# The keys for the row maxima dealt by GpSimd inside the attention instead of in the projections, and the query stacks set to one during the projections

## The chip, the cores and the metric

One core of a Trainium2 chip runs the whole program. The metric is the device time of one execution in microseconds, the median of several runs.

## What is computed

Two pre-norm transformer layers over 4096 tokens of width 256. The change touches only the first one's attention, in which each head is 16 wide (the whole 4096 tokens are one batch, unlike the sizes written in the module):

```
def _L0_attn_ref(x, Wq, bq, Wk, bk, Wv, bv, Wo, bo):
    q = _split_heads(x @ Wq.T + bq)          # 16 heads of 16
    k = _split_heads(x @ Wk.T + bk)
    v = _split_heads(x @ Wv.T + bv)
    scores = jnp.einsum('hbnd,hbmd->hbnm', k, q) * SCALE
    attn = jax.nn.softmax(scores, axis=-1)
    out = jnp.einsum('hbnm,hbmd->hbnd', attn, v)
    out = jnp.moveaxis(out, 0, 2).reshape(x.shape[0], x.shape[1], DIM)
    return out @ Wo.T + bo
...
x = x + _L0_attn_ref(_layernorm(x, axis=-1), ...)
```

The softmax of a row n (a key) runs over all 4096 queries m, so the row's maximum is needed before its exponentials.

## The kernel before

The program is a row of phases with a barrier between them: `setup_phase` (weights), `qkv0_phase` (projections of layer 0), `attention_phase`, `ffn0_phase`, three phases of layer 1, `moe_phase`. Each engine has its own instruction stream; the streams meet at semaphores written by hand. DMAs are issued from two queues: SP's, where nearly everything goes, and POOL's, for the attention's results.

**`qkv0_phase`** goes over 8 blocks of 512 tokens. PE projects queries (c = 0, 1) and keys (c = 2, 3), ACT (`high`, L461) and DVE (`low`, L541) split each result into a coarse and a fine float part (`parts`), and SP stores them to DRAM (`QS`, `KS`). The layer norm of the next block runs in between on the same engines; its last step on DVE is `ln_lo` (L176), for which PE waits. POOL has three jobs for each block: `fine_parts` of c = 1 (bf16 thirds `fine_q`), then `deal` for c = 2 and 3, then `fine_parts` of c = 3 (`fine_k`). `deal` writes a copy of the key parts in another order of columns (column q*4+i goes to i*128+q), which SP stores to DRAM as `KAD`. The phase ends when all the stores have landed.

**`attention_phase`** works on two heads at a time (a pair, e = 0, 1) in 8 pairs of 8 blocks of 512 keys: 64 steps. For each block PE first makes all the scores once as tiles `A` (`unit_a`, L781, from the dealt keys `KA` and the query stack `QST`), from which DVE takes the maxima (L894, one instruction for two tiles, 32 for a block, then `neg`, L901). POOL splits the negated maxima (`shift_parts`, NM and NF), and SP puts them as extra rows into the key stacks `KST` and `KF`. Two steps later PE makes the scores again, now shifted (`unit_s` L794 from `KST`, `unit_fine` L802 from `KF` and `QF`), ACT takes the exponential (L871), and PE multiplies with the values (L814, from `VH`). PE's stream is written out by hand: in the step of block t it interleaves `A` of block t+1 (and, from its 11th of 16 rounds on, of block t+2) with the second scores of block t.

The loads are SP's. At the start of step t SP waits until PE has made the second scores of block t-1 and then issues `load_k` for block t+3: 6 DMAs into `KA` from `KAD`, 6 into `KST` from `KS`, 6 into `KF`. In the first step of a pair it goes on with `load_q` for the next pair: 6 DMAs of 256 KB into `QST` and 6 of 64 KB into `QF`. Rows 48 and up of the query stacks must hold ones; DVE sets both stacks to one at the phase's start (L905, L906), and `rows_set` tells SP. PE, ACT, SP and POOL run their steps in hardware loops whose body is 16 steps (two pairs), so PE and ACT jump back after steps 15, 31 and 47.

Of the kernel before, what the change touches and what calls it, by code (L numbers as in the profile page):

```python
# [20 lines left out]
P = 128  # L21
# [293 lines left out]

def qkv0_phase(nc, d, K, V_all):

    with ExitStack() as ctx:  # L320
# [7 lines left out]
        fine = [{1: sb(f"fine_q{s}", [P, FINE, OB], BF16), 3: sb(f"fine_k{s}", [P, FINE, TB], BF16)} for s in range(2)]  # L328
        dealt = [sb(f"dealt{s}", [P, KC, PARTS, TB], F32R) for s in range(2)]
        qk_bias = sb("qk_bias", [P, 4], F32)  # L330
# [10 lines left out]
        summed, fine_ready, rest_ready, pool_passed = (sem(n) for n in ("summed", "fine_ready", "rest_ready", "pool_passed"))  # L341
        dealt_ready, dealt_stored = sem("dealt_ready"), [sem(f"dealt_stored{s}") for s in range(2)]
        ln = LayerNorm("ln0", nc, sb, sem, K["ones"], [xT], xT_ready, ln_ps[:, 0, :], ln_ps[:, 1, :], 2)
# [5 lines left out]
        with nc.Block() as block:  # L349
            @block.sync  # L350
            def _(sp):
# [7 lines left out]
                def blocks(half, i, slot, following):  # L359
# [5 lines left out]
                    for c in range(4):  # L365
# [26 lines left out]
                for s in range(2):  # L392
                    sp.wait_ge(qk_stored[s], count(16 * 4 * NB // 2))
                    sp.wait_ge(fine_stored[s], count(16 * 2 * NB // 2))
                    sp.wait_ge(dealt_stored[s], count(16 * KC * NB // 2))

# [48 lines left out]
            def _(act):  # L445
# [6 lines left out]
                def high(half, i, slot, c):  # L452
                    act.wait_ge(qk_done, count(i * 4 + (c + 1)))
                    act.wait_ge(qk_stored[slot], count(half * 64))
                    if c == 1:
                        act.wait_ge(summed, count(i * 2 + 1))
                    if c >= 2:
                        act.wait_ge(dealt_ready, count((i * KC + (c - 1)) * PARTS))
# [28 lines left out]
            def _(pool):  # L487
# [29 lines left out]

                def deal(half, i, slot, c):
                    pool.wait_ge(low_ready, count(i * 4 + (c + 1)))
                    pool.wait_ge(dealt_stored[slot], count(half * 32))  # L520
                    alone(pool, pool_passed)
                    for j in range(PARTS):
                        nc.gpsimd.tensor_copy(dealt[slot][:, c - 2, j, :].bitcast(F32).rearrange("p (i q) -> p i q", i=TT),
                                              parts[slot][:, c, j, :].bitcast(F32).rearrange("p (q i) -> p i q", i=TT)
                                              ).then_inc(dealt_ready, 1)
# [125 lines left out]

def attention_phase(nc, d, K, V_all):

# [4 lines left out]
    with ExitStack() as ctx:  # L658
        sb = lambda n, s, t: ctx.enter_context(nc.sbuf_tensor(n, s, t))
        sem = ctx.enter_context(PhaseSemaphores(nc, "att"))  # L660
        ps = lambda n, s: ctx.enter_context(nc.psum_tensor(n, s, F32))
        QST = sb("QST", [P, 2, T], F32R)
        KST = sb("KST", [P, K_SLOTS, TB], F32R)
# [5 lines left out]
        KA = sb("KA", [P, K_SLOTS, TB], F32R)  # L669
        QF = sb("QF", [P, 2, T // 2], BF16)  # L670
        KF = sb("KF", [P, K_SLOTS, TB], BF16)
# [8 lines left out]
        k_loaded = [sem(f"k_loaded{i}") for i in range(K_SLOTS)]  # L680
        passed, rows_set, ones_set, vh_ready = (sem(n) for n in ("passed", "rows_set", "ones_set", "vh_ready"))
        ahead_moved = sem("ahead_moved")
# [3 lines left out]
        neg_ready, neg_high, neg_low = sem("neg_ready"), sem("neg_high"), sem("neg_low")  # L686
        neg_fine, neg_left = sem("neg_fine"), sem("neg_left")
        shift_loaded = [sem(f"shift_loaded{i}") for i in range(2)]
        o_stored = sem("o_stored", from_zero=True)
        Q_LOAD = 16 * (2 * len(K_PARTS) + len(FINE_K))  # L690
        K_LOAD = 16 * (4 * len(K_PARTS) + len(FINE_K))
        SHIFT = 16 * (2 * PARTS + FINE)
# [13 lines left out]
        with nc.Block() as block:  # L706
            @block.sync
            def _(sp):
# [47 lines left out]
                load_k(0, 0)  # L756
                sp.wait_ge(rows_set, count(2))
# [4 lines left out]
                sp.wait_ge(rows_set, count(4))  # L762
                with sp.Fori(0, HPAIRS // 2 - 1) as two:
# [12 lines left out]
            def _(pe):  # L776
# [42 lines left out]
                def step(two, hp, nb):  # L819
                    t = number(two, hp, nb)  # L820
                    for q in range(2, MC + 2, 2):
# [4 lines left out]
                        if u == 0:  # L826
                            block = hp * NB + nb + ahead
                            pe.wait_ge(k_loaded[a_nb % K_SLOTS], count((two * 4 + (block // K_SLOTS + 1)) * K_LOAD))
                            if a_nb == 0:
# [17 lines left out]

                pe.wait_ge(rows_set, count(2))
                pe.wait_ge(q_loaded[0], count(Q_LOAD))
                pe.wait_ge(k_loaded[0], count(K_LOAD))  # L850
                for u in range(MC):
                    units_a(0, u, 0, 0)
                pe.wait_ge(k_loaded[1], count(K_LOAD))
                for u in range(LEAD):
# [35 lines left out]
            def _(dve):  # L890
# [25 lines left out]
            def _(pool):  # L916
                def values_of(pair, slot):
                    for e in range(2):
                        nc.gpsimd.tensor_copy(VH[:, slot, e, :, 0:HD],
                                              V_all[:, :, bass.ds(pair * HD + e * P, HD)]).then_inc(vh_ready, 1)  # L920

                def shift_parts(b, par):
# [17 lines left out]

                def step(t, pair, hp, nb, next_pair):
                    if next_pair is not None:
# [18 lines left out]
                nc.gpsimd.memset(VH[:, :, :, :, HD:2 * HD], 1.0).then_inc(ones_set, 1)  # L961
                pool.wait_ge(ones_set, count(1))
                values_of(0, 0)
                shift_parts(0, 0)
                with pool.Fori(0, HPAIRS // 2 - 1) as two:
                    for hp in range(2):
                        for nb in range(NB):
                            step(number(two, hp, nb), two * 2 + hp, hp, nb, two * 2 + (hp + 1) if nb == 0 else None)
                for hp in range(2):
                    pair = HPAIRS - 2 + hp  # L970
                    for nb in range(NB):
                        step(pair * NB + nb, pair, hp, nb, pair + 1 if nb == 0 and hp == 0 else None)

# [1119 lines left out]
def scratch(nc):  # L2093
    t = lambda n, s, dt: nc.dram_tensor(n, s, dt).ap()
    return {"X0T": t("X0T", (D, T), F32), "QS": t("QS", (PARTS, D, T), F32),
            "KS": t("KS", (PARTS, D, T), F32), "QFD": t("QFD", (FINE, P, T // 2), BF16), "KAD": t("KAD", (PARTS, D, T), F32), "KFD": t("KFD", (FINE, P, T), BF16), "NUM": t("NUM", (D, T), F32), "DEN": t("DEN", (D, T), F32),
            "X2T": t("X2T", (D, T), F32), "X3T": t("X3T", (D, T), F32),
# [5 lines left out]
def program(nc, d):  # L2103
    d = {**d, **scratch(nc)}
    with ExitStack() as ctx:
# [8 lines left out]
        with ExitStack() as weights:  # L2114
# [5 lines left out]
            with ExitStack() as att:  # L2120
                V_all = att.enter_context(nc.sbuf_tensor("V_all", [P, MC, D], F32))
                qkv0_phase(nc, d, K, V_all)
                attention_phase(nc, d, K, V_all)
            ffn0_phase(nc, d, K)
# [30 lines left out]
```

## Time and profile before

| | us |
|---|---|
| median of 3 runs (4844.75 to 4852.0) | 4845.29 |
| the profiled execution, its own time | 4846.32 |
| its span, first to last instruction | 4844.7 |
| end of POOL's last projection work / start of the attention | 197.4 / 202.3 |
| first score tile A on PE | 228.2 |
| 64 steps of attention | about 2,500 |

The stages follow one another, so a step that gets shorter in one of them shortens the whole, unless a later wait takes it back. PE is busy for 93% of the span, and in the attention nearly always.

### The profile page before, as it was taken

The page shows a single profiled execution, that of the slowest core. Times are in us where ns is not written, and L with a number is a line of the kernel's source. Part 1 is how long each engine was busy: PE and PEld are TensorE (multiplying, and loading weights), DVE is VectorE, ACT ScalarE, POOL GpSimd, SP SyncE. Part 2 cuts the span into 40 slices and gives each one's busy share as a digit, 9 for nine tenths or more (in the row PEclk, how much of TensorE's full clock was granted, in tenths as well). Part 3 has the DMA queues.
Part 4 walks back from the last instruction along what each step waited for, and adds up shares of the span by engine and source line. Part 5 has one row for each costly group of instructions (what it writes and reads, how often), then busy time and mean ns, then how long its engine had stood idle before and what let it go on. Part 6 is the DMA issues. An engine that isn't in the chain of part 4 may idle for free. (4 is left out here: it accounts for less than half of the span.)

```text
span 4844.7 us, 107645 instructions
## 1 busy us (share of the span) xinstructions
PE 4509.8 (93%) x36227; PEld 2729.0 (56%) x36227; DVE 3645.8 (75%) x3699; ACT 3157.8 (65%) x5605; POOL 541.7 (11%) x1382
## 2 busy tenths in 40 slices
PE   6599999999999999999999969999885799999999
PEld 4344444444444444444444447777654478888887
DVE  4599999899999999999999956555355554444444
ACT  3158888788888888888888834444464454444444
POOL 4501111111111111111111100000000000000000
PEclk8789999999999999999999979999998899999999
DMA  5611110200202012012122220010001300000000
GB/s 174 190 29 21 24 28 18 34 18 18 34 18 34 19 21 35 18 31 65 39 56 45 44 88 28 25 35 9 27 17 48 123 14 9 13 13 13 13 4 14
DMA packets 217985, 182.41 MB, mean 38 GB/s; under 512 B 128032, under 2 KB 167632, under 8 KB 216448
## 3 DMA queue, kind: packets, MB, share of 16 engines
q1 hardware_dynamic: 201152, 167.99, 14.0%
q0 software_dynamic: 16384, 8.42, 0.7%
q8 instruction: 283, 4.64, 0.4%
q14 instruction: 166, 1.36, 0.1%
HBM read 120.47 MB, written 71.89 MB: 40 GB/s over the span
## 5 line engine op out<-in xcount | busy, mean ns | idle before, releaser
L894 DVE TENSOR_REDUCE PM<-A 128x2 f32<-128x1024 f32 x2092 | 2457.2, 1220 | 97.3 <-PE A L781 64.9
L871 ACT ACTIVATE PR<-SB 128x512 f32<-128x512 f32 x4100 | 2121.1, 603 | 367.2 <-PE SB L794 354.6
L814 PE MATMUL PV<-PR,VH 128*32 128x256 f32 x16384 | 1293.4, 387 | 3.5 <-issue 3.5
L781 PE MATMUL A<-QST,KA 48*128 48x512 f32 x4184 | 1196.4, 476 | 67.0 <-DMA QF<-QFD 40.8
L814 PEld LDWEIGHTS PV<-PR,VH 128*32 128x32 f32 x16384 | 433.2, 110 | 557.9 <-issue 367.0
L781 PEld LDWEIGHTS A<-QST,KA 48*128 48x128 f32 x4184 | 428.7, 187 | 525.1 <-issue 457.8
L794 PE MATMUL SB<-KST,QST 50*128 50x512 f32 x3075 | 689.8, 411 | 5.1 <-ACT PR L871 4.6
L794 PEld LDWEIGHTS SB<-KST,QST 50*128 50x128 f32 x3075 | 387.9, 187 | 213.3 <-ACT PR L871 209.3
L2045 DVE TENSOR_TENSOR m_h_lo<-m_h_full,m_h_hi 128x512 fp32r<-128x512 f32 x320 | 221.6, 693 | 276.5 <-ACT m_h_hi L1945 276.2
L802 PE MATMUL SB<-KF,QF 99*32 99x512 bf16 x4100 | 414.9, 384 | 1.2 <-ACT PR L871 1.2
L1939 ACT ACTIVATE m_h_full<-m_h,constants 128x512 f32<-128x512 f32 x320 | 219.6, 686 | 255.4 <-PE m_h L69 254.2
L1945 ACT CAST m_h_hi<-m_h_full 128x512 fp32r<-128x512 f32 x320 | 198.6, 621 | 249.9 <-DVE m_h_full L2042 247.9
L2042 DVE TENSOR_TENSOR m_h_full<-m_h_full,m_c 128x512 f32<-128x512 f32 x256 | 175.0, 684 | 217.8 <-ACT m_h_full L1939 190.3
L1247 DVE SCALAR_TENSOR_TENSOR chosen<-gate_out,h_ps 128x512 f32<-128x512 f32 x128 | 87.1, 681 | 182.1 <-PE h_ps L69 181.7
L953 POOL DMA_DIRECT2D NUM<-OS x256 | 126.7, 495 | 864.1 <-ACT OS L882 800.6
L1186 ACT ACTIVATE h_full<-chosen,constants 128x512 f32<-128x512 f32 x128 | 92.3, 721 | 198.4 <-DVE chosen L1247 198.4
L67 PE MATMUL m_h<-ln_hi,moe_w_hi 128*128 128x512 f32 x512 | 209.0, 408 | 0.0
L67 PE MATMUL m_y<-m_h_hi,moe_w_hi 128*128 128x512 f32 x512 | 201.5, 393 | 1.8 <-DVE m_h_lo L2045 1.8
L68 PE MATMUL m_h<-ln_lo,moe_w_hi 128*128 128x512 f32 x512 | 202.6, 396 | 0.0
L69 PE MATMUL m_h<-ln_hi,moe_w_lo 128*128 128x512 f32 x512 | 202.1, 395 | 0.0
L68 PE MATMUL m_y<-m_h_lo,moe_w_hi 128*128 128x512 f32 x512 | 202.0, 394 | 0.0
L69 PE MATMUL m_y<-m_h_hi,moe_w_lo 128*128 128x512 f32 x512 | 199.7, 390 | 0.0
(280 smaller groups left out, 5503.6 us busy)
## 6 DMA issues: line engine op xcount, KB each, us to landing
QST<-QS SPq DMA_DIRECT2D x54, 256.0 KB, 9.0
KA<-KAD SPq DMA_DIRECT2D x402, 32.0 KB, 1.8
KST<-KS SPq DMA_DIRECT2D x402, 32.0 KB, 1.9
QS<-parts SPq DMA_DIRECT2D x16, 512.0 KB, 5.6
KS<-parts SPq DMA_DIRECT2D x16, 512.0 KB, 4.7
KAD<-dealt SPq DMA_DIRECT2D x16, 512.0 KB, 3.3
m_x<-X3T SPq DMA_DIRECT2D x16, 512.0 KB, 3.8
moe_w_lo<-W SPq DMA_DIRECT2D x16, 512.0 KB, 10.0
```

Of the source, the lines that this page charges most:

```text
L67: nc.tensor.matmul(out, w[0], x[0], start=first, stop=False)
L68: nc.tensor.matmul(out, w[0], x[1], start=False, stop=False)
L69: return nc.tensor.matmul(out, w[1], x[0], start=False, stop=last)
L781: return nc.tensor.matmul(A[:, u % 2 * 2 + e, :], keys, QST[rows, slot, j * TB:(j + 1) * TB], start=True, stop=True)
L794: nc.tensor.matmul(SB[:, s_bank(v), :], QST[rows, slot, c * P:(c + 1) * P], KST[rows, nb % K_SLOTS, :], start=True, stop=True).then_inc(s_ ...
L802: mm = nc.tensor.matmul(SB[r * 2 * HD:(r + 1) * 2 * HD, s_bank(v), :], QF[0:FINE_ROWS, slot, at:at + 2 * HD], KF[0:FINE_ROWS, nb % K_SLOTS ...
L814: mm = nc.tensor.matmul(PV[at:at + 2 * HD, 0:HB], VH[:, slot, e, c, :], PR[:, (2 * c + e) % P_SLOTS, b * HB:(b + 1) * HB], start=(c == 0), ...
L871: nc.scalar.activation(PR[:, v % P_SLOTS, :], SB[:, s_bank(v), :], ACT.Exp, scale=SCALE).then_inc(s_free, 1)
L894: nc.vector.tensor_reduce(PM[:, par, :, i, j:j + 1], A[:, u % 2 * 2:u % 2 * 2 + 2, :], AX.X, ALU.max).then_inc(a_free, 1)
L1939: nc.scalar.activation(h_full[:, c % RING, :], h_ps[:, c % 2, :], ACT.Silu, bias=bias).then_inc(full_ready, 1)
L1945: nc.scalar.copy(h[0][:, c % RING, :], h_full[:, c % RING, :]).then_inc(hi_ready, 1)
L2045: nc.vector.tensor_tensor(h[1][:, c % RING, :], h_full[:, c % RING, :], h[0][:, c % RING, :].bitcast(F32), ALU.subtract).then_inc(lo_ready, 1)
```

## The change

- `deal` is gone from `qkv0_phase`, with its buffers, SP's 16 stores into `KAD`, and ACT's and SP's waits on it.
- In the attention SP no longer loads `KA`. POOL makes `KA` from `KST` itself, by two copies (48 rows of 512 columns each, one for each head of the pair) in the same order of columns. It does so for block t+2 at the start of its step t, once the block's loads have landed, and for blocks 0 and 1 at the phase's start. PE waits for `ka_ready` instead of the loads.
- `QST` and `QF` are now allocated around both phases, and POOL sets them to one at the start of `qkv0_phase`. DVE's four memsets and the waits on `rows_set` are gone.

```diff
 qkv0_phase
-                    for k in range(KC):
-                        sp.wait_ge(dealt_ready, count(((i + 2) * KC + (k + 1)) * PARTS))
-                        alone(sp, passed)
-                        sp.dma_start(d["KAD"].rearrange("j (k p) n -> p k j n", p=P)[:, k, :, ds(i, TB)],
-                                     dealt[slot][:, k, :, :].bitcast(F32)).then_inc(dealt_stored[slot], 16)
...
                 def blocks(half, i, slot, following):
                     fine_parts(half, i, slot, 0, 1)
-                    deal(half, i, slot, 2)
-                    deal(half, i, slot, 3)
                     fine_parts(half, i, slot, 1, 3)
 
                 pool.sem_inc(summed, 4)
-                pool.sem_inc(dealt_ready, 2 * KC * PARTS)
+                nc.gpsimd.memset(QF[:, :, :], 1.0)
+                nc.gpsimd.memset(QST[:, :, :].bitcast(F32), 1.0)
...
 attention_phase
                 def load_k(pair, nb):
                     cols, ready = slice(nb * TB, (nb + 1) * TB), k_loaded[nb % K_SLOTS]
-                    load_stack(KA[:, nb % K_SLOTS, :], "KAD", K_PARTS, pair, cols, ready)
...
-                for s in range(2):
-                    nc.vector.memset(QF[:, s, :], 1.0).then_inc(rows_set, 1)
-                    nc.vector.memset(QST[:, s, :].bitcast(F32), 1.0).then_inc(rows_set, 1)
...
+                def deal(b, slot):
+
+                    for e in range(2):
+                        rows = slice(e * HALF, e * HALF + STACK)
+                        nc.gpsimd.tensor_copy(KA[rows, slot, :].rearrange("p (i q) -> p i q", i=TT),
+                                              KST[rows, slot, :].rearrange("p (q i) -> p i q", i=TT)
+                                              ).then_inc(ka_ready, 1)
+                        pool.wait_ge(ka_ready, count(b * 2 + (e + 1)))
+                        alone(pool, passed)
...
-                def step(t, pair, hp, nb, next_pair):
+                def step(t, two, hp, nb, next_pair):
+                    pair = HPAIRS - 2 + hp if two is None else two * 2 + hp
+                    block = hp * NB + nb + 2
+                    turns = (HPAIRS // 2 - 1 if two is None else two) * 4 + (block // K_SLOTS + 1)
+                    pool.wait_ge(k_loaded[block % K_SLOTS], count(turns * K_LOAD))
+                    alone(pool, passed)
+                    deal(t + 2, block % K_SLOTS)
                     if next_pair is not None:
```

How the instructions move, on the two engines that matter. First POOL in one block of the projections (whole and rest are scratch), before:

```order
L514 REGISTER_ALU
L510 CAST fine_q<-rest 128x256
L519 REGISTER_ALU
L523 COPY dealt<-parts 128x512 x2
L519 REGISTER_ALU
L523 COPY dealt<-parts 128x512 x2
L502 ISA
L504 TENSOR_TENSOR whole<-parts 128x512
```

and after:

```order
L504 REGISTER_ALU
L500 CAST fine_q<-rest 128x256
L490 REGISTER_ALU
L492 ISA
L494 TENSOR_TENSOR whole<-parts 128x512
```

The four copies between the last `fine_q` and the first `fine_k` operation are gone. Now POOL in the attention, from one step's DMAs into the next, after (before, no `KA` row stood there):

```order
L940 DMA NUM<-OS 16x256
L940 DMA DEN<-OS 16x256
L943 REGISTER_ALU
L897 COPY KA<-KST 48x512
L900 ISA
L897 COPY KA<-KST 48x512
```

The two copies come behind the stores of the previous step and ahead of the split of the maxima. SP at the start of the attention (16 rows a DMA), before:

```order
L713 DMA KA<-KAD 16x512 x6
L713 DMA KST<-KS 16x512 x6
L718 DMA KF<-KFD 16x512 x6
L713 DMA QST<-QS 16x4096 x6
L718 DMA QF<-QFD 16x2048 x6
```

and after:

```order
L692 DMA KST<-KS 16x512 x6
L697 DMA KF<-KFD 16x512 x6
L692 DMA QST<-QS 16x4096 x6
L697 DMA QF<-QFD 16x2048 x6
```

Ahead of every load of the query stack there are now 12 DMAs instead of 18.

## Rows read from the trace of the kernel before

**Rows 1.** Attention steps, windows: length, then busy (count) by engine, clock, DMA share, GB/s.
```profile
657.75:696.13 38.38, 38.38 (x435) 18.20 (x432) 37.56 (x33) 33.25 (x66) 5.19 (x15) 1.00 0.10 19
617.71:657.75 40.04, 38.82 (x435) 18.58 (x435) 38.20 (x34) 33.56 (x66) 5.20 (x16) 1.00 0.09 18
1249.21:1289.46 40.25, 38.78 (x435) 18.55 (x435) 38.17 (x34) 33.54 (x66) 5.20 (x15) 1.00 0.09 18
889.11:940.70 51.59, 45.40 (x434) 21.80 (x432) 37.86 (x33) 33.59 (x65) 6.36 (x18) 0.83 0.36 53
1520.87:1565.27 44.40, 41.24 (x435) 19.77 (x432) 37.65 (x33) 33.47 (x66) 6.36 (x17) 0.92 0.43 62
2145.47:2191.15 45.68, 41.80 (x435) 20.14 (x432) 37.67 (x33) 33.59 (x66) 6.36 (x17) 0.93 0.42 59
```
**Rows 2.** Timeline of POOL: the last projection block and the attention's first instruction.
```profile
183.35 0.74 POOL L504 TENSOR_TENSOR whole<-parts 128x256 f32<-128x256 f32 x1 [0.27 <-POOL fine_k L510]
...
187.24 4.16 POOL L523 COPY dealt<-parts 128x512 f32<-128x512 f32 x4
191.36 1.26 POOL L504 TENSOR_TENSOR whole<-parts 128x512 f32<-128x512 f32 x1
...
196.81 0.61 POOL L510 CAST fine_k<-rest 128x512 bf16<-128x512 f32 x1 [0.17 <-POOL rest L513]
202.41 1.80 POOL L961 MEMSET VH<- 128x2048 f32 x1 [5.00 <-POOLq L100]
```
**Rows 3.** Timeline of DVE in the projections: ln_lo alone, then beside POOL's copies.
```profile
45.08 1.23 DVE L176 TENSOR_TENSOR ln_lo<-ln_xc,ln_hi 128x1024 fp32r<-128x1024 f32 x1 [1.11 <-ACT ln_hi L190]
...
156.71 1.92 DVE L176 TENSOR_TENSOR ln_lo<-ln_xc,ln_hi 128x1024 fp32r<-128x1024 f32 x1 [0.45 <-ACT ln_hi L190]
```
**Rows 4.** Timeline of SP at the start of the attention, then in step 8.
```profile
202.25 2.69 SPq L713 DMA_DIRECT2D KA<-KAD  x6
...
590.18 3.11 SPq L713 DMA_DIRECT2D KA<-KAD  x6
...
599.93 2.75 SPq L713 DMA_DIRECT2D QST<-QS  x6
```
**Rows 5.** Timeline of PE: starts that followed an idle time.
```profile
228.19 1.22 PE L781 MATMUL A<-QST,KA 48*128 48x512 f32 x4 [40.83 <-DMA QF<-QFD]
...
618.92 0.49 PE L794 MATMUL SB<-KST,QST 50*128 50x512 f32 x1 [1.39 <-ACT PR L871]
...
905.93 0.80 PE L781 MATMUL A<-QST,KA 48*128 48x512 f32 x2 [3.37 <-issue]
...
927.24 0.41 PE L814 MATMUL PV<-PR,VH 128*32 128x256 f32 x2 [2.82 <-issue]
```
**Rows 6.** DMA queues in 596.8 to 598.2 (packets, MB, share of 16 engines).
```profile
q8 instruction: 1, 0.02, 3.9%
```
**Rows 7.** The same in 598.2 to 614, when QST and QF load.
```profile
q1 hardware_dynamic: 360, 1.75, 88.0%
q0 software_dynamic: 66, 0.03, 0.8%
```
**Rows 8.** The same in 614 to 617.
```profile
q8 instruction: 1, 0.02, 3.1%
```
**Rows 9.** One line's instructions each: ns min/median/max, first and last start.
```profile
L894 DVE TENSOR_REDUCE PM<-A x2092: 1211/1217/1229, 229.0 to 2782.3; 128x2 f32<-128x1024 f32 x191
...
L919 POOL COPY VH<-V_all x16: 607/609/613, 204.3 to 2167.4; 128x512 f32 x12, 128x512 f32<-128x512 f32 x4
...
L523 POOL COPY dealt<-parts x32: 1083/1116/2127, 59.3 to 190.3; 128x512 f32<-128x512 f32 x32
```
**Rows 10.** Timeline of POOL in step 8, and at the jump back in step 16.
```profile
600.84 1.16 POOL L919 COPY VH<-V_all 128x512 f32 x2 [2.44 <-DMA DEN<-OS]
617.71 0.19 POOL L925 CAST NM<-neg 128x8 fp32r<-128x8 f32 x1 [15.70 <-DVE neg L901]
...
913.71 1.16 POOL L919 COPY VH<-V_all 128x512 f32 x2 [5.49 <-PE PV L814]
```

More of the change, by code:

```diff
@@ L313, with qkv0_phase @@
 OB = TB // 2
-def qkv0_phase(nc, d, K, V_all):
+def qkv0_phase(nc, d, K, V_all, QST, QF):
     with ExitStack() as ctx:
@@ L328, in qkv0_phase @@
         fine = [{1: sb(f"fine_q{s}", [P, FINE, OB], BF16), 3: sb(f"fine_k{s}", [P, FINE, TB], BF16)} for s in range(2)]
-        dealt = [sb(f"dealt{s}", [P, KC, PARTS, TB], F32R) for s in range(2)]
         qk_bias = sb("qk_bias", [P, 4], F32)
@@ L341, in qkv0_phase @@
         summed, fine_ready, rest_ready, pool_passed = (sem(n) for n in ("summed", "fine_ready", "rest_ready", "pool_passed"))
-        dealt_ready, dealt_stored = sem("dealt_ready"), [sem(f"dealt_stored{s}") for s in range(2)]
         ln = LayerNorm("ln0", nc, sb, sem, K["ones"], [xT], xT_ready, ln_ps[:, 0, :], ln_ps[:, 1, :], 2)
@@ L516, in fine_parts @@
                             left = rest[j]
[L518 to L525, printed above, removed]
                 def blocks(half, i, slot, following):
                     fine_parts(half, i, slot, 0, 1)
-                    deal(half, i, slot, 2)
-                    deal(half, i, slot, 3)
                     fine_parts(half, i, slot, 1, 3)
                 pool.sem_inc(summed, 4)
-                pool.sem_inc(dealt_ready, 2 * KC * PARTS)
+                nc.gpsimd.memset(QF[:, :, :], 1.0)
+                nc.gpsimd.memset(QST[:, :, :].bitcast(F32), 1.0)
                 overlapped(pool, blocks)
@@ L649, in constant_loads, with attention_phase @@
     return loads
-def attention_phase(nc, d, K, V_all):
+def attention_phase(nc, d, K, V_all, QST, QF):
     with ExitStack() as ctx:
@@ L661, in attention_phase @@
         ps = lambda n, s: ctx.enter_context(nc.psum_tensor(n, s, F32))
-        QST = sb("QST", [P, 2, T], F32R)
         KST = sb("KST", [P, K_SLOTS, TB], F32R)
@@ L680, in attention_phase @@
         k_loaded = [sem(f"k_loaded{i}") for i in range(K_SLOTS)]
-        passed, rows_set, ones_set, vh_ready = (sem(n) for n in ("passed", "rows_set", "ones_set", "vh_ready"))
+        passed, ones_set, vh_ready = (sem(n) for n in ("passed", "ones_set", "vh_ready"))
         ahead_moved = sem("ahead_moved")
@@ L687, in attention_phase @@
         neg_fine, neg_left = sem("neg_fine"), sem("neg_left")
+        ka_ready = sem("ka_ready")
         shift_loaded = [sem(f"shift_loaded{i}") for i in range(2)]
@@ L690, in attention_phase @@
         Q_LOAD = 16 * (2 * len(K_PARTS) + len(FINE_K))
-        K_LOAD = 16 * (4 * len(K_PARTS) + len(FINE_K))
+        K_LOAD = 16 * (2 * len(K_PARTS) + len(FINE_K))
         SHIFT = 16 * (2 * PARTS + FINE)
@@ L756, in _ @@
                 load_k(0, 0)
-                sp.wait_ge(rows_set, count(2))
                 load_q(0, 0)
@@ L826, in step @@
                         if u == 0:
-                            block = hp * NB + nb + ahead
-                            pe.wait_ge(k_loaded[a_nb % K_SLOTS], count((two * 4 + (block // K_SLOTS + 1)) * K_LOAD))
+                            pe.wait_ge(ka_ready, count((t + (ahead + 1)) * 2))
                             if a_nb == 0:
@@ L846, in step @@
                         values(t, q - 1, hp)
-                pe.wait_ge(rows_set, count(2))
                 pe.wait_ge(q_loaded[0], count(Q_LOAD))
-                pe.wait_ge(k_loaded[0], count(K_LOAD))
+                pe.wait_ge(ka_ready, count(2))
                 for u in range(MC):
                     units_a(0, u, 0, 0)
-                pe.wait_ge(k_loaded[1], count(K_LOAD))
+                pe.wait_ge(ka_ready, count(4))
                 for u in range(LEAD):
@@ L962, in _ @@
                 pool.wait_ge(ones_set, count(1))
+                for b in range(2):
+                    pool.wait_ge(k_loaded[b], count(K_LOAD))
+                    deal(b, b)
                 values_of(0, 0)
@@ L967, in _ @@
                         for nb in range(NB):
-                            step(number(two, hp, nb), two * 2 + hp, hp, nb, two * 2 + (hp + 1) if nb == 0 else None)
+                            step(number(two, hp, nb), two, hp, nb, two * 2 + (hp + 1) if nb == 0 else None)
                 for hp in range(2):
@@ L971, in _ @@
                     for nb in range(NB):
-                        step(pair * NB + nb, pair, hp, nb, pair + 1 if nb == 0 and hp == 0 else None)
+                        step(pair * NB + nb, None, hp, nb, pair + 1 if nb == 0 and hp == 0 else None)
 class WeightCut:
@@ L2120, in program @@
             with ExitStack() as att:
-                V_all = att.enter_context(nc.sbuf_tensor("V_all", [P, MC, D], F32))
-                qkv0_phase(nc, d, K, V_all)
-                attention_phase(nc, d, K, V_all)
+                asb = lambda n, s, t: att.enter_context(nc.sbuf_tensor(n, s, t))
+                V_all = asb("V_all", [P, MC, D], F32)
+                QST, QF = asb("QST", [P, 2, T], F32R), asb("QF", [P, 2, T // 2], BF16)
+                qkv0_phase(nc, d, K, V_all, QST, QF)
+                attention_phase(nc, d, K, V_all, QST, QF)
             ffn0_phase(nc, d, K)
```

7 lines of the change are left out of this document (1 added, 6 removed).

## The prediction

> **What bounds the kernel now.** I read the attention first, since it holds half of the time: the windows by step. In a plain step of 38.38 us PE is busy for all of it, DVE for 37.56 and POOL for 5.19 [rows 1]. PE is the bound there, DVE has 0.8 us to spare, POOL far more. So a microsecond on POOL in the attention is free unless PE waits for it, and a saving in SP's queue is worth something only where a transfer is late. I then looked for steps longer than the plain one, and for the seams between the phases.
>
> Three kinds of longer steps stand out, all in the 40 us after a load of the query stack [rows 1]. (a) The first step of a pair inside the loop body: 40.04 us, 1.7 more. There are three alike, of which two are shown; the fourth such step, outside the loop, has only 0.4. (b) The step after the jump back at step 16: 51.59. (c) The ones at steps 32 and 48: 44.40 and 45.68. The timeline of PE says what ended the idle time [rows 5]: at 905.93 "issue" after 3.37 us, the jump itself; at 927.24 once more "issue", 2.82 us, in the middle of the stream; at 618.92 an ACT that PE had itself kept waiting. The clock of step 16 is 0.83 against 1.00, so the pause is followed by PE at its lower level.
>
> The DMA queues explain the second pause. An instruction packet of 16 KB passes in 596.8 to 598.2 [rows 6]. From 598.2 to 614, while QST and QF come in, the data queues hold 88% of the engines' time and not one instruction packet passes [rows 7]. The next one is in 614 to 617 [rows 8], and 618.92 is where PE had to pause. I read this as instructions queued behind the query stack: PE lives on what it has, and runs dry if the load ends too late.
>
> **The change part by part.**
>
> *Projections, inside.* POOL loses four copies a block (32 instructions, 1.12 us median [rows 9]), but PE waits for DVE's `ln_lo` there and not for POOL. What of POOL touches that chain is a clash: `ln_lo` takes 1.23 us alone and 1.92 when POOL copies [rows 3]. The 0.69 could go. But at that moment POOL will now run its sum of the two parts in place of the copy (1.26 us at 191.36 against 4.16/4 = 1.04 for a copy [rows 2]), so the clash may stay. The bounds are 7 x 0.69 = 4.8 us gained and, if DVE has to sit out the whole longer instruction, about 7 x 0.2 = 1.4 lost. I take 1 lost, since the row nearest to it is a clash, only with a somewhat longer partner.
>
> The Trainium skill bears on this (SBUF — State Buffer, Who interferes with whom): a VectorE instruction with two SBUF inputs shuts out, or is shut out by, a GpSimd instruction that reads SBUF, for the whole instruction. 1.92 fits a wait for the first copy plus 1.23. By that rule the sum of the parts locks as the copy does, and the term is a loss of 1; by the row alone it could as well be zero.
>
> *Projections, start.* POOL now sets 8192 + 4096 elements a partition to one. Its own row is 1.80 us for 2048 floats [rows 2], so 7.2 us for QST and 1.8 to 3.6 for QF. Its first work needs projected parts, and those come only after the first `ln_lo`, which ends at 46.3 [rows 3], while the phase begins at about 21. So I cost this at nothing; without that cover it would be 11 us.
>
> *Projections, end.* This is a plain gain. In the last block POOL starts `fine_q` at 183.35, copies from 187.24 for 4.16 us, and ends `fine_k` at 197.42; the attention's first POOL instruction follows at 202.41 [rows 2]. Nothing else is at work by then that the phase's end waits for. Without the copies the end is 4.2 us earlier, and `fine_q` starts some 0.3 earlier, because the block before no longer pushes it. With the lost 1 of above: **-3.5 us**.
>
> *Attention, start.* PE's first A waits for QF, 228.19 [rows 5]. SP's six KA DMAs take 2.69 us from 202.25 on [rows 4], all ahead of it: **-2.7 us**. DVE's memsets ended in time before and are no term. The new copies for block 0 need only KST and KF, issued ahead of the query stack; two copies and their waits, about 2.5 us, lie under that. For block 1 there are 37 us.
>
> *Attention, steps.* Each gets two copies on POOL. The price lies between 0.61 (the copy of VH) and 2.13 (the worst dealt copy); I take 1.1, the dealt copy's median, since it is the same order of columns [rows 9]: 2.4 us a step with waits. The place: POOL is free at 600.84 in step 8 and next needed at 617.71, when the maxima are ready [rows 10]. That leaves 14 us, and PE asks for the new keys at about the same moment. Nothing on the path: **0**. In the other direction, do copies slow DVE's maxima, which have only 0.8 us to spare? 2092 of them lie between 1211 and 1229 ns, the ones beside 16 copies of VH among them [rows 9]. No.
>
> *Attention, loads of the query stack.* SP reaches QST earlier by one group of six DMAs: 3.11 us in step 8, 2.69 at the start [rows 4]. The load therefore ends 3 us earlier against PE's stream, and the blocked instructions come 3 us earlier. The pauses that came from it were 1.39 us in step 8 and 2.82 in step 16 [rows 5], and step 48's is shorter still by its length. All are shorter than 3. So the three steps of 40 us lose 1.7 each, **-5.0**. Step 32 had no second pause and is the pattern for the other two: 51.59 and 45.68 go to 44.40, **-7.2 and -1.3**. Bounds: nothing of it (-0), all of it (-13.5).
>
> *Sum:* -3.5 - 2.7 - 5.0 - 8.5 = -19.7. From the profiled execution's own 4846.3 that is 4826.6; the median of the runs lies 1.0 under the profiled one, so **4826**.
>
> **The rivals.**
>
> A (the above), 4826: chance 0.50.
>
> B, only the seams gain: the pauses don't come from the load's end but from its length, and shift with it. For it: the length is unchanged, 1.9 MB, and PE fetches at fixed places of its stream, so a fetch that got in ahead of the load (step 32) can now be the blocked one. The gains of steps 16 and 48 may then only change places. 4846.3 - 6.2 - 1 = 4839. The Trainium skill would have it so (Runtime: NRT & Kernel Launch, Instruction fetch mechanics): it calls the refill of a straight stream mostly hidden and a taken branch the costly case, and the branches stay. The row at 618.92, no branch, speaks against it. Chance 0.27.
>
> C, slower: the load starts 3 us earlier and catches the fetch before. The packet of 596.8 to 598.2 [rows 6] lies 2.8 us ahead of QST's issue at 599.93 [rows 4]; moved by 3.1, the issue is at 596.8, level with it. If that packet has to wait for the load's end, at about 613, PE runs dry some 9 us before. With the low clock behind it (a pause of 2.82 cost 7.2) that is 13 us, three or four times: -6 - 5 - 8 + 45, about 4872. It decides once the packet misses by about 1 us; against it, in step 32 a packet got through just after the load began. Chance 0.10.
>
> D, slower: the copies hold up DVE's maxima after all. 64 x (2.2 - 0.8) = 90 us, about 4917. [rows 9] is against it: 0.03.
>
> E, a late key block at the jumps. POOL jumps back too; at step 16 its VH copy came 5.49 us after the last one ended instead of 2.44 [rows 10], so it fetched as well, at the edge of the load. With the load 3 us earlier POOL's fetch may wait for its end, 12 us later, near 923. The keys would be ready near 928, and PE asks for them 27 us after 905.93, at 932. It just fits; if not, 4 us each at two jumps: 4834. Chance 0.10.
>
> **How the numbers follow.** A measurement of this kernel tells 0.2%, 9.7 us, from no change: below 4835.6 is faster, above 4855 slower. A is faster (0.49 of 0.50), B mostly the same (0.06 faster, 0.20 same, 0.01 slower), E half and half, C and D slower. Together faster 0.60, same 0.26, slower 0.14. The likeliest case's own range is 4821 to 4832: 5 us either way for the clash on `ln_lo` and for whether a pause is wholly gone. The range for 8 in 10 takes in B and E, and leaves out C and D and a little below: 4820 to 4847.
>
> **What would show it.** In the profile after: POOL's last projection work ends near 193 and the attention's first POOL instruction is near 198; PE's first A is near 222; the plain step is still 38.4 to 38.7; DVE's maxima still 1217 ns; POOL's copies near 1.1 us; PE never waits for KA; steps 8, 24 and 40 go from 40 to 38.4, and steps 16, 32, 48 are all near 44.4. I am wrong if those six steps keep or grow their extra (B or C), if `ln_lo` or the maxima take longer (D), or if PE's A waits for a POOL copy (E).

## The result: 7 us faster, under half of what was forecast

The changed kernel takes 4840.19 us (median of 14 runs, 4836.76 to 4844.95) against 4847.61 for the kernel before on the same chips: ratio 0.9984, 95% interval 0.9976 to 0.9992. The profiled execution took 4839.0 with a span of 4837.4. The forecast was 4826, a gain of 19.7, with 4820 to 4847 as its range; the profiled pair shows 7.3. A gain of 0.16% lies inside the 0.2% that the prediction called no change. The time itself is what rival B gave, 4839, and that is luck for the most part: B had the seams gain 6 to 7 us and the plain steps nothing, while the seams together gained nothing here and the plain steps 4.6.

By stage, from the two profiles (a minus is a gain):

| | before | after | forecast | measured |
|---|---|---|---|---|
| end of POOL's last projection work | 197.4 | 200.7 | -3.5 | +3.2 |
| from the attention's first POOL instruction to PE's first A | 25.8 | 22.7 | -2.7 | -3.1 |
| first full step | 43.54 | 41.78 | 0 | -1.8 |
| steps 8, 24, 40, 56 | 159.4 | 154.9 | -5.0 | -4.6 |
| the three steps after a jump | 141.7 | 141.0 | -8.5 | -0.7 |
| what is left | | | 0 | -0.3 |

The end of the projections, windows of the two seams first. The timeline of POOL after, answering to [rows 2]:

```profile
194.60 1.26 POOL L494 TENSOR_TENSOR whole<-parts 128x512 f32<-128x512 f32 x1 [0.27 <-POOL fine_q L500]
...
200.05 0.61 POOL L500 CAST fine_k<-rest 128x512 bf16<-128x512 f32 x1 [0.17 <-POOL rest L503]
205.62 1.80 POOL L948 MEMSET VH<- 128x2048 f32 x1 [4.96 <-POOLq L100]
212.26 1.07 POOL L897 CAST KA<-KST 48x512 fp32r<-48x512 f32 x1 [4.83 <-DMA KF<-KFD]
213.49 1.08 POOL L897 CAST KA<-KST 48x512 fp32r<-48x512 f32 x1 [0.17 <-POOL KA L897]
```

The attention's first instruction on POOL is at 205.62, 3.2 us later than before, where the forecast had it about four earlier. The keys wait for KF (4.83) and are dealt long before PE needs them. SP and PE at the start, answering to the first parts of [rows 4] and [rows 5]:

```profile
205.46 2.68 SPq L692 DMA_DIRECT2D KST<-KS  x6
...
210.95 2.73 SPq L692 DMA_DIRECT2D QST<-QS  x6
```

```profile
228.33 1.22 PE L757 MATMUL A<-QST,KA 48*128 48x512 f32 x4 [33.59 <-DMA QF<-QFD]
```

The query stack is issued 5.5 us after the phase's start and not 8.3, and PE's first A follows 22.7 us after POOL's first instruction. Those 3 us came as worked out (2.4 in a second profile of each kernel). The attention's steps, in the windows of [rows 1] (length, busy time by engine, clock):

```profile
654.89:693.27 38.38, 38.38 (x435) 18.16 (x432) 37.58 (x33) 33.32 (x66) 7.48 (x17) 1.00 0.07 13
616.17:654.89 38.72, 38.66 (x435) 18.32 (x432) 37.96 (x34) 33.40 (x66) 7.49 (x17) 1.00 0.07 13
886.13:933.80 47.67, 41.86 (x435) 20.07 (x432) 37.65 (x33) 33.70 (x66) 8.65 (x19) 0.93 0.39 54
1512.18:1559.42 47.24, 43.30 (x435) 20.76 (x432) 37.75 (x33) 33.71 (x66) 8.66 (x20) 0.89 0.39 54
2137.77:2183.85 46.08, 41.45 (x435) 20.00 (x432) 37.66 (x33) 33.59 (x66) 8.67 (x20) 0.93 0.38 55
```

The plain step is 38.38 again, with POOL at 7.48 instead of 5.19. The step of 40.04 is now 38.72, which is plain too: in both kernels every second step takes 38.4 us and the others 38.7. The three behind a jump are 47.67, 47.24 and 46.08, where I expected 44.4 for all. The new copies and DVE's maxima, one line's instructions each, answering to [rows 9]:

```profile
L897 POOL CAST KA<-KST x132: 1070/1126/1267, 212.3 to 2745.3; 48x512 fp32r<-48x512 f32 x132
...
L868 DVE TENSOR_REDUCE PM<-A x2092: 1215/1218/1229, 229.2 to 2774.7; 128x2 f32<-128x1024 f32 x191
```

The copies take 1126 ns (forecast 1.1 us) and DVE's maxima are untouched by 132 of them: rival D is out. PE's waits ahead of `A` are for QF, for DVE's maxima and "issue", never for a copy, so E is out too.

The projections give the first miss away. The timelines of DVE and POOL, answering to [rows 3], and PE's starts behind the same `ln_lo`:

```profile
163.24 2.17 DVE L176 TENSOR_TENSOR ln_lo<-ln_xc,ln_hi 128x1024 fp32r<-128x1024 f32 x1 [0.45 <-ACT ln_hi L190]
```

```profile
163.06 1.27 POOL L494 TENSOR_TENSOR whole<-parts 128x512 f32<-128x512 f32 x1 [4.31 <-DVE parts L521]
```

```profile
86.04 0.79 PE L67 MATMUL qk_ps<-ln_hi,wt_hi 128*128 128x512 f32 x1 [3.69 <-DVE ln_lo L176]
86.63 0.63 PE L68 MATMUL qk_ps<-ln_lo,wt_hi 128*128 128x512 f32 x1
...
106.09 0.79 PE L67 MATMUL qk_ps<-ln_hi,wt_hi 128*128 128x512 f32 x1 [3.70 <-DVE ln_lo L176]
...
126.43 0.79 PE L67 MATMUL qk_ps<-ln_hi,wt_hi 128*128 128x512 f32 x1 [3.69 <-DVE ln_lo L176]
```

POOL's sum starts 0.18 us ahead of `ln_lo`, which then takes 2.17 us; beside the copy it took 1.92. That is 0.25 us a block. By the Trainium skill (SBUF — State Buffer, Who interferes with whom) a VectorE instruction with two SBUF inputs contends with a GpSimd one that reads SBUF. The trace agrees: `ln_lo` took 0.94 us more than its 1.23 alone, and the sum had 1.09 left to run when it began. But PE's pause grows with it from 3.45 to 3.70, and its first products behind the pause take 0.79 and 0.63 us, its lower clock, in all three places shown. In the kernel before the same line reads:

```profile
85.65 0.79 PE L67 MATMUL qk_ps<-ln_hi,wt_hi 128*128 128x512 f32 x1 [3.44 <-DVE ln_lo L176]
...
104.13 0.49 PE L67 MATMUL qk_ps<-ln_hi,wt_hi 128*128 128x512 f32 x1 [3.45 <-DVE ln_lo L176]
...
121.51 0.49 PE L67 MATMUL qk_ps<-ln_hi,wt_hi 128*128 128x512 f32 x1 [3.72 <-DVE ln_lo L176]
```

Here two of three come back at 0.49, the upper clock, and the last of them even behind a pause of 3.72. Of the seven products in this place, behind the second to the eighth `ln_lo`, four came back low before, and six after. The stretch from `ln_lo`'s end to the next block's mean subtraction, which is PE's first product and the mean, was 28.45 us in sum before, and is 35.4 after. There are six such stretches, behind the second to the seventh `ln_lo` (the recorded expectations speak of seven); with the one behind the first they sum to 34.2 and 41.0.

### The profile page after: what moved, and what is told of

It is laid out like the page before. It is cut to its first block and busy times, and to the rows that moved or that the text cites. A ratio compares the mean times of both kernels' runs of the same rounds, so it can differ in the third digit from the quotient of the medians.

```text
span 4837.4 us, 107214 instructions
## 1 busy us (share of the span) xinstructions
PE 4511.4 (93%) x36227; PEld 2730.4 (56%) x36227; DVE 3635.5 (75%) x3695; ACT 3158.7 (65%) x5605; POOL 667.6 (14%) x1484
## 5 line engine op out<-in xcount | busy, mean ns | idle before, releaser
L1816 POOL CAST pick_pair<-pick 128x128 fp32r<-128x128 f32 x256 | 84.9, 332 | 950.6 <-PE m_c L1842 948.7
## 6 DMA issues: line engine op xcount, KB each, us to landing
moe_w_lo<-W SPq DMA_DIRECT2D x16, 512.0 KB, 10.4
```

## The experiments

S is the theory that the projections lost time by the longer clash and the lower clock after PE's pause; M, its rival, that the memsets moved to POOL are behind the loss; T, that the query stack's load holds PE's instructions back. The times are medians; the kernel before was measured beside each set of runs, at 4843.9 to 4848.1, and the ratios are to it. The changed kernel's own ratio is 0.9984 (0.9976 to 0.9992). "Stretches" are the six of the last paragraph, from the one profile of each run.

**A second profile of each kernel.** No edit.

> The kernel before once more, for a second profile. Theory S: the seven stretches sum to 27 to 29 us, PE's pauses 3.45. Theory T: steps 8, 24 and 40 at 40.0 to 40.3 us again, and the three jumps at 44 to 52 with no fixed pattern. If the stretches sum to 35, or the steps of 40 us are gone, the difference between the two kernels was a difference between executions.

> The changed kernel once more. Theory S: the stretches sum to 35 to 36 us, pauses 3.70, POOL's last projection work ends at 200 to 202. Theory T: no step of 40 us outside the jumps, each jump step 46 to 49. Stretches near 28 would say that the loss in the projections is luck.

Measured in the profiles: before, stretches 27.4, jumps 46.07, 42.76 and 43.36, steps 8, 24, 40 and 56 at 39.7 to 43.0, 4837.9 us. After, stretches 35.8, jumps 50.13, 47.47 and 48.58, no other long step, 4847.0 us. So the two profiled executions of one kernel differ by 8 us (29 runs of the kernel before lie between 4830.9 and 4860.3), and the two kernels may even stand the other way round. The projections' loss and the gain in steps 8, 24, 40 keep their side and are the kernels' own. At the jumps the changed kernel is worse in this pair, 146.2 against 132.2 us, and was level in the first. Three of the six jump steps lie outside what was expected (42.76 and 43.36 below it, 50.13 above).

**The four copies back** (stretches, first test of S).

```diff
                     fine_parts(half, i, slot, 0, 1)
+                    deal(half, i, slot, 2)
+                    deal(half, i, slot, 3)
                     fine_parts(half, i, slot, 1, 3)
```

> The changed kernel with POOL's four copies of the key parts put back into each block of the projections (into a scratch buffer, not stored). Theory S (what was lost in the projections is the clash on DVE's ln_lo, 2.17 us beside POOL's sum instead of 1.92 beside the copies, which lengthens PE's pause from 3.45 to 3.70 us and leaves PE at its lower clock after it in more blocks): ln_lo back to 1.92, PE's pause back to 3.45, the seven stretches from ln_lo's end to the next mean-subtraction sum to about 28 us instead of 35. The last copies come back too (+4.2), so POOL's last projection work ends at 197 to 198 and the whole is 2 to 3 us under the changed kernel, 4837. Rival M (the loss comes from the memsets or the new places in SBUF): the stretches stay at 35 us, and the whole is 4 us slower than the changed kernel, 4844.

Measured: 4836.66, ratio to the kernel before 0.9973 (0.9962 to 0.9985). `ln_lo` 1.90, pause 3.42, stretches 31.4: half of the way back to 28. The extra work lengthens the end of the phase by 4.9 us, and yet POOL's last projection work ends at 200.7 as in the changed kernel. The median is 3.5 us lower, but the intervals of the two ratios overlap, so the runs don't show a gain. The stretches moved the way S says and not the way M says; the size missed.

**`ln_lo` first.**

```diff
                     fine_parts(half, i, slot, 0, 1)
+                    if following:
+                        pool.wait_ge(ln.lo_ready, count(i + 2))
+                        alone(pool, pool_passed)
                     fine_parts(half, i, slot, 1, 3)
```

> The changed kernel, but POOL starts the bf16 thirds of the keys only when DVE's ln_lo of the next block is done. Theory S: ln_lo takes 1.23 us, PE's pause falls to 2.8 us, the stretches sum to 22 to 28 us, and the phase ends 10 us or more earlier (0.94 a block and 7 of clock): 4826 to 4833 in all. Rival M: ln_lo falls to 1.23 but the clock after the pause stays low, 7 x 0.94 = 6.6 us gained: 4834. If the wait itself costs (POOL is late for the next block's fine_q), no gain, 4840.

Measured: 4831.58, ratio 0.9966 (0.9953 to 0.9980), 8.6 us under the changed kernel. DVE and PE in one block, and POOL at the end:

```profile
101.53 1.23 DVE L176 TENSOR_TENSOR ln_lo<-ln_xc,ln_hi 128x1024 fp32r<-128x1024 f32 x1 [0.45 <-ACT ln_hi L190]
```

```profile
102.90 0.49 PE L67 MATMUL qk_ps<-ln_hi,wt_hi 128*128 128x512 f32 x1 [2.75 <-DVE ln_lo L176]
```

```profile
188.22 0.61 POOL L500 CAST fine_k<-rest 128x512 bf16<-128x512 f32 x1 [0.17 <-POOL rest L503]
193.76 1.81 POOL L951 MEMSET VH<- 128x2048 f32 x1 [4.93 <-POOLq L100]
```

`ln_lo` is back to 1.23 and PE's pause is 2.75; the stretches are 28.6, and the last projection work ends at 188.8. In the profile the blocks' shorter chain (7 x 0.94) and the stretches give about half of the gain each.

**DVE sets the query stacks.** The four memsets back on DVE at the attention's start.

> The changed kernel with the query stacks set to one by DVE at the start of the attention, as before, not by POOL in the projections. Theory S: no change in the projections; SP now reaches the query stack at 5.5 us and DVE's first pair of memsets ends 6.5 us after the phase's start, so it is 1 to 2 us later: 4841 to 4842. Rival M (POOL's memsets disturb the start of the projections): the phase ends up to 6 us earlier, 4835.

Measured: 4839.49, ratio 0.9983 (0.9972 to 0.9994), no difference from the changed kernel; stretches 35.7. Where the ones are written makes no difference, and M is out. PE's first A comes 24.3 us after POOL's first instruction, 1.6 and 0.9 later than in the two profiles of the changed kernel, about as expected.

**The query stack two loads at a time.**

```diff
...                 # load_q now takes the numbers of the DMAs to issue
-                    if nb == 0:
-                        load_q(following, 1 - hp)
+                    if 1 <= nb <= 6:
+                        load_q(following, 1 - hp, (nb - 1, nb + 5))
```

> The changed kernel, but the 12 DMAs of a query stack are issued two at a time in steps 1 to 6 of the pair, not all in step 0. Theory B2 (a block of 15 us of 8 KB packets holds instruction packets back for about 10 us wherever it begins, so the jumps at steps 16, 32 and 48 get a second pause): no second pause, the three steps after a jump take 44.4 or less instead of 47.7, 47.2 and 46.1, 8 us or more gained: 4832. Rival (the second pause belongs to the jump itself and not to the load): the three steps keep 46 to 48 us, 4840.

Measured: 4825.51, ratio 0.9954 (0.9937 to 0.9972), 14.7 us under the changed kernel. The windows of its three steps behind a jump:

```profile
888.25:931.07 42.82, 39.75 (x435) 18.89 (x432) 37.53 (x33) 33.49 (x66) 8.71 (x19) 0.96 0.07 14
1509.67:1552.22 42.55, 39.76 (x435) 18.87 (x432) 37.58 (x33) 33.47 (x66) 8.68 (x19) 0.96 0.08 14
2130.91:2173.87 42.96, 39.75 (x435) 18.73 (x432) 37.55 (x33) 33.49 (x66) 8.68 (x19) 0.96 0.07 13
```

No second pause; 42.8, 42.6 and 43.0 us. The first pause, the jump's own, stays (2.8 to 3.2 us). The load issued in one go was the cause of the second, and these three steps give 12.7 of the 14.7 us.

**KA last, on the kernel before.** Only the order in SP's queue.

```diff
                     if nb == 0:
                         load_q(following, 1 - hp)
+                    if nb + 3 < NB:
+                        load_ka(pair, nb + 3)
+                    else:
+                        load_ka(following, nb + 3 - NB)
...                 # load_ka is the six KA loads, taken out of load_k
```

> The kernel before, with nothing of the change, but in every step of the attention SP issues the six KA loads last, behind the query stack's, so that the query stack starts 3 us earlier. Theory T (the end of the load decides the pauses of steps 8, 24 and 40, its length those after the jumps): the three steps of 40.0 to 40.3 us become 38.4 to 38.7, 5 us gained, the three steps after a jump stay at 45 to 50 each; 4843 against 4848. Rival (the pauses vanished because 6 of 18 small loads are gone): the steps keep 40 us, no change. In the projections ln_lo is 1.92 and PE's pause 3.45 as before, and theory S wants the seven stretches below 32 us, a second sample of the kernel before.

Measured: 4840.00, ratio 0.9989 (0.9977 to 1.0002). In the profile steps 8, 24 and 40 are 38.7 to 38.8, the jumps 47.7, 46.5 and 45.6 with a second pause in all three, the stretches 27.4. With the KA traffic all there, the earlier start of the load alone takes the pauses of the plain steps away. The whole time is 6.7 us under the kernel before, but the interval of the ratio takes in no change, so the 5 us are shown by the profile and not by the runs.

**The query stack first,** 5.5 us earlier still, on the changed kernel.

> The changed kernel, but in the first step of a pair the query stack is loaded ahead of the key loads, 5.5 us earlier still. My rival C (a load that starts earlier catches the instruction packet before): steps 8, 24 and 40 show a pause of several us each and take 45 us or more, and the first fetch behind a jump is blocked too, steps of 50 us or more: 4860 or more. If a packet that is asked for at the load's begin gets through: steps 8, 24 and 40 stay at 38.4 to 38.7 and the jumps at 46 to 48, 4840.

Measured: 4864.20, ratio 1.0038 (1.0027 to 1.0049), 24 us slower than the changed kernel. PE in step 8 and at the first jump:

```profile
608.97 0.63 PE L790 MATMUL PV<-PR,VH 128*32 128x256 f32 x4 [1.75 <-issue]
```

```profile
911.47 0.80 PE L757 MATMUL A<-QST,KA 48*128 48x512 f32 x2 [8.04 <-issue]
```

Behind the jump PE now waits 8.04 us: the very first fetch is held back. The jump steps are 53.0, 50.4 and 53.8, the plain ones behind the load 40.1 to 40.8. My rival C was a real mechanism, with the wrong place: 5.5 us more were needed for it, and most of its price lies at the jumps. The plain steps at 40.1 to 40.8 are far from the 45 or more that I expected.

**The whole load in step 4.**

> The changed kernel, but the whole query stack (12 DMAs in one go) is loaded in step 4 of the pair, four steps away from the jump, not in step 0. Theory T (a load of 15 us holds the instructions back; PE's stock lasts over it in the middle of the stream if the load's begin is right, and does not last behind a jump): the steps after a jump take 42.5 to 43, steps 4, 12, 20 and so on 38.4 to 38.7, or up to 40.5 if the load's begin falls badly there: 4826 to 4832. Rival (a load of this length costs the same wherever it stands): steps 4, 12, 20 and so on grow by what the jumps lose, 4840.

Measured: 4837.52, ratio 0.9985 (0.9975 to 0.9996). The jumps fall to 43.9, 44.1 and 42.6 us, but steps 4, 20 and 36 grow to 40.6, 41.4 and 44.2. The jumps are 10.4 us shorter in sum than in the changed kernel's first profile, and steps 4, 20 and 36 are 11.0 us longer than plain ones. The sum is the rival's, and T's 4826 to 4832 is missed. But the rival's reason, the same cost wherever the load stands whole, fails too: the same whole load in steps 12, 28, 44 and 52 of this run leaves them at 38.4. So a whole load can hurt away from the jump as well: in the first pair of the loop's body it did, in the second it didn't.

**Spread, on the kernel before.**

> The kernel before, with the query stack's loads two at a time in steps 1 to 6 and nothing else. Theory T: steps 8, 24, 40 at 38.4 to 38.7 (5 us) and the three steps after a jump at 42.5 to 43 (13 us): 18 us gained, 4830. It is then 5 us slower than the same edit on the changed kernel, which is what the change is worth without the query stack's part: 2.7 us at the attention's start, 4.2 at the projections' end, less what the projections lose. If the change saves time in the steps in yet another way: more than 8 us between the two. Seven stretches below 32 us again by theory S.

Measured: 4830.36, ratio 0.9969 (0.9957 to 0.9981): 16 us gained, 4.9 us over the same edit on the changed kernel, as expected. Stretches 28.7. One jump step of the three stayed at 45.87, not with a second pause but with PE coming back at its lower clock.

**Both edits, on the changed kernel.**

> The changed kernel with both edits: the query stack's loads two at a time in steps 1 to 6, and POOL's bf16 thirds of the keys after ln_lo. If the two gains are independent (one lies in the projections, one at the jumps of the attention), they add: 4840 - 14.7 - 8.6 = 4817, phase end and steps after the jumps as in the two single runs (POOL's last projection work near 189, jumps 42.5 to 43). If the projections' gain of the single run was luck of the clock: 4825.

Measured: 4812.75, ratio 0.9936 (0.9918 to 0.9954). This is the best of the study, 27 us under the changed kernel and 34 under the kernel before, measured beside it (4846.73). The single gains, 8.6 and 14.7, would add to 4817; the 4 us below that are no more than the medians of the kernel before differ by. In its profile the last projection work ends at 184.5, the stretches are 25.4, the jumps 42.5, 42.5 and 42.8.

**Both edits, on the kernel before.** POOL's wait for `ln_lo` stands between its second and third copy.

> The kernel before with the same two edits as the best one so far: the query stack two loads at a time, and POOL's third and fourth key copy and the bf16 thirds after ln_lo. It tells what the change itself is worth once both side effects are out of the way: by the seams alone 4.2 us at the projections' end and 2.7 at the attention's start, so 4819 to 4820 against 4812.75; ln_lo 1.23 and PE's pause 2.75 in both. If POOL, with its longer block, is late for the next block here, the difference is larger, 10 us or more.

Measured: 4833.81, ratio 0.9976 (0.9966 to 0.9985), 21 us over the same on the changed kernel; I expected 7. In the profiles the end of the phase is 5.3 us longer than in the best run and the attention's start 2.7, which is the change's own worth; the stretches are 7.5 us longer and the jumps 6.7. Its `ln_lo` is 1.23 and its pause mostly 2.75, and yet the stretches are 32.9 and two jump steps 45.8, with PE back at its lower clock. This goes against S: without the clash the stretches are longer than the 28.7 of the run before with it. And pause length alone doesn't fix the clock: at 2.75 us of pause the stretches were 25.4, 28.6 and 32.9.

## Why the forecast was wrong, point by point

**Projections, inside: the failed term.** I had "I take 1 lost" for the clash. From the end of the first `ln_lo` to that of the last, the phase took 129.8 us before and 138.0 after: 8.2 lost, not 1. The clash itself cost 0.25 us a block, 1.7 in all, a little over my bound of 1.4. What I left out is the clock behind it. Stretches of the kernel with the copies: 28.5, 27.4, 27.4, 28.7 (two profiles of the kernel before, one with only SP's order changed, one with only the load spread). With the sum in their place: 35.4, 35.8, 35.7, 35.8, 35.8, 35.8. No overlap, about 7 us apart. [Rows 3] showed the clash; PE's timeline, which I had not put beside it, shows that the next product comes back at 0.49 or 0.79 us, and that was the larger price: 6 of 7 low in all six profiles with the sum beside `ln_lo`, 3 or 4 of 7 in the four others.

What sends PE back low is open. The two edits of the changed kernel that moved the clash (copies back, `ln_lo` first) lowered the stretches as S says, but the copies-back run still had 5 of 7 low with pauses of 3.42, and a like wait on the kernel before raised the stretches from 28.7 to 32.9, in one profile each. Nor is it the length of the single pause: in the four profiles with 3 or 4 low, the five products behind pauses of 3.63 to 3.72 all came back high, and of those behind 3.43 to 3.46 eight of fourteen came back low.

**Projections, end.** This term was right: from the last `ln_lo` to the end of POOL's work it was 21.4 us and is 16.4, 4.9 us saved against 4.5 forecast, and with the copies back it is 21.4 again. It was eaten by the term above. **Attention, start** was right (2.7 forecast, 3.1), and **memsets at nothing** as well: 10.4 us (3.51 and 6.92) under an idle POOL.

**Attention, steps: right.** 2.3 us on POOL, nothing on the path.

**Steps 8, 24, 40: right,** and for the reason given. The KA-last run shows it with nothing else changed. Their extra was a little smaller than the 1.7 forecast for each (1.3, 1.5 and 1.6), since I compared steps whose plain length is 38.7 with one of 38.4.

**The jumps: the second failed term,** "51.59 and 45.68 go to 44.40". The forecast was that the load begins and ends 3 us earlier against PE's stream there too, and that the blocked instructions then come earlier. The first half came, unevenly. The timeline of SP at the jump in step 16, of the kernel before and then of the changed one:

```profile
900.06 2.79 SPq L713 DMA_DIRECT2D KA<-KAD  x6
902.94 3.67 SPq L713 DMA_DIRECT2D KST<-KS  x6
906.79 3.64 SPq L718 DMA_DIRECT2D KF<-KFD  x6
910.65 2.75 SPq L713 DMA_DIRECT2D QST<-QS  x6
```

```profile
897.06 4.38 SPq L692 DMA_DIRECT2D KST<-KS  x6
901.63 4.06 SPq L697 DMA_DIRECT2D KF<-KFD  x6
905.91 2.76 SPq L692 DMA_DIRECT2D QST<-QS  x6
```

Before, QST is issued 4.7 us behind PE's restart at 905.93 [rows 5]; after, 3.3 behind the one at 902.59: a shift of 1.4 us, as SP's small loads take 3.6 to 4.4 us a group here. At steps 32 and 48 the shift is 2.9 and 3.9. The second half failed. PE's blocked packet came 18.0, 7.8 and 16.4 us behind the restart before, and 17.2, 18.5 and 17.6 after. I took step 32 for the rule, and it was the lucky one: there an instruction packet slipped in just after the load began. QST is issued at 1542.61, and the queues of the kernel before in 1543 to 1546 (packets, MB, share) still show one, at 1545.27:

```profile
q1 hardware_dynamic: 79, 0.52, 108.9%
q8 instruction: 1, 0.02, 3.5%
```

An earlier load closes that door. The DMA queues of the changed kernel in step 16, first 908.5 to 919.5, then 919.5 to 923:

```profile
q1 hardware_dynamic: 167, 1.20, 93.6%
q14 instruction: 1, 0.01, 0.6%
```

```profile
q1 hardware_dynamic: 180, 0.34, 62.1%
q8 instruction: 1, 0.02, 3.1%
q14 instruction: 1, 0.01, 1.1%
```

and PE's restarts in steps 16, 32 and 48, with the second pause in all three:

```profile
902.59 0.51 PE L757 MATMUL A<-QST,KA 48*128 48x512 f32 x2 [2.99 <-issue]
922.99 0.40 PE L790 MATMUL PV<-PR,VH 128*32 128x256 f32 x1 [2.82 <-issue]
...
1528.86 0.80 PE L757 MATMUL A<-QST,KA 48*128 48x512 f32 x2 [3.21 <-issue]
1550.12 0.40 PE L790 MATMUL PV<-PR,VH 128*32 128x256 f32 x1 [0.72 <-issue]
...
2154.27 0.80 PE L757 MATMUL A<-QST,KA 48*128 48x512 f32 x2 [3.01 <-issue]
2174.56 0.40 PE L790 MATMUL PV<-PR,VH 128*32 128x256 f32 x1 [1.62 <-issue]
```

The 16 KB packet (q8) that comes some 8 us behind the restart where no load is in the way passes only at 919.75. The 42 jumps of the 14 profiles, without the three of the run with the query stack first, by when the load is issued:

| QST issued behind PE's restart, us | jumps | PE's next 16 KB packet behind the restart, us | with a second pause over 0.5 us |
|---|---|---|---|
| no whole load in this step | 15 | 7.3 to 9.7 | 0 |
| 4.6 to 5.5 (the kernel before, twice) | 6 | 7.8 to 18.0 | 3 |
| 0.7 to 3.3 (the changed kernel and edits of it, KA last) | 18 | 16.7 to 18.5 | 18 |

So the earlier load stands in front of the fetch at every jump, while the kernel before got off without a second pause in three of six (packets at 7.8, 10.1 and 14.4 us). That is how rival B would have it for the jumps, by the load's length; but for the plain steps its end decided, and there B was wrong. The pauses are not the whole length of such a step: step 16 had two in both kernels (3.37 and 2.82, then 2.99 and 2.82) and took 51.59 and 47.67 us, at a clock of 0.83 and 0.93.

The Trainium skill (Runtime: NRT & Kernel Launch, Instruction fetch mechanics) names the taken branch as what stalls the fetch, and each jump did cost PE 2.7 to 3.4 us here in every run but the one with the query stack first. The same section calls the refill of a straight stream mostly hidden. While a long load runs the measurement says otherwise: 1.39 us at 618.92 before, none with the load spread.

**First full step.** 1.8 us that I had at zero. It took 41.1 to 41.8 in seven of the nine profiles made from the changed kernel, and 43.5 to 43.8 in four of the five made from the kernel before. The difference is in the clock: 0.72 before and 0.76 after, and 0.69 in the longest of all (45.4, `ln_lo` first). It is not the query stack's load, since with the load spread the step took 41.5 (changed kernel) and 43.6 (kernel before), as with it in one go. What raises the clock sooner is open.

## What to carry to other kernels

A transfer that nobody waits for can still cost time: 12 DMAs in one go with large rows kept PE's instructions out for more than 11 us, and dealing them out two at a time was worth more than the whole change. When an engine's idle time falls in front of PE, read PE's next products too: a quarter of a microsecond more of clash went with a microsecond a block in clock, though the runs don't show that the one caused the other. And before a gain is booked for the seams, look which instruction will run in the place of the one removed.

## What the runs showed of the hardware

- PE's clock behind a pause did not follow from the pause's length alone. With five of seven pauses at 3.69 to 3.71 us, 6 of 7 products came back at the lower level (0.79 us for 512 columns, against 0.49), in six profiles out of six; with three or four of seven at 3.43 to 3.46, 3 or 4 of 7. But in these latter profiles all five behind 3.63 to 3.72 came back high (one is in the kernel before, at 121.51), and with pauses mostly 2.75 the six stretches took 25.4, 28.6 and 32.9 us in three kernels.
- While the 12 DMAs of a query stack (1.97 MB) moved, PE's next 16 KB instruction packet came 16.7 to 18.5 us behind a jump's restart in 18 jumps of 18 with the load issued 0.7 to 3.3 us behind it, against 7.3 to 9.7 in 15 jumps without such a load.
- The two profiled executions of each kernel differed by 8 us. The three steps behind the jumps differed by 9.5 us in the kernel before and by 5.2 in the changed one.
- A GpSimd copy of 48 partitions takes as long as one of 128 (1126 and 1116 ns, 512 columns, the same order).
